# Cross attention on one core: scores in four strips of 32 rows, row sums from a column of ones

**Profile.** The page is one execution under the profiler, slowest core; times in us unless marked ns, Lnnn a source line. Parts: engine busy times, 40 slices in busy tenths (PEclk is TensorE's granted clock), DMA queues, the critical chain, the costliest instruction groups (busy, mean ns, idle before and its releaser), DMA issues. The chain is left out here.

```text
span 1001.8 us, 16829 instructions
## 1 busy us (share of the span) xinstructions
PE 819.9 (82%) x5227; PEld 710.8 (71%) x5243; DVE 656.8 (66%) x1256; ACT 437.0 (44%) x1101; POOL 488.6 (49%) x399
## 2 busy tenths in 40 slices
PE   4315899999996169999999970599759799999996
PEld 3114788888885069999999970377557677777775
DVE  7985565665653459999999966678757633433333
ACT  4643555555561135655555541588625122212210
POOL 3744743433433556556556538545260744444442
PEclk9757999999996579999999995699859899999999
DMA  4014000000005447777777713000021111111101
GB/s 175 0 24 141 1 2 1 0 0 0 0 1 189 178 138 205 219 207 210 217 205 215 211 48 110 1 1 0 2 64 49 37 56 37 55 44 48 55 0 42
DMA packets 40454, 79.82 MB, mean 80 GB/s; under 512 B 5984, under 2 KB 20448, under 8 KB 40416
## 3 DMA queue, kind: packets, MB, share of 16 engines
q1 hardware_dynamic: 33968, 70.57, 23.6%
q10 hardware_dynamic: 4912, 4.59, 1.3%
q0 software_dynamic: 1536, 4.20, 1.3%
HBM read 68.33 MB, written 11.01 MB: 79 GB/s over the span
## 5 line engine op out<-in xcount | busy, mean ns | idle before, releaser
L84 POOL TENSOR_TENSOR c_w_lo<-c_w,c_w_hi 128x512 fp32r<-128x512 f32 x105 | 140.0, 1334 | 97.2 <-ACT c_w_hi L959 96.0
L84 POOL TENSOR_TENSOR e_h_lo<-e_hid,e_h_hi 128x512 fp32r<-128x512 f32 x48 | 64.8, 1349 | 137.1 <-DVE e_h_hi L1982 137.1
L91 PE MATMUL gu_ps<-xT_hi,c_w_hi 128*128 128x256 f32 x420 | 121.1, 288 | 1.4 <-DVE xT_lo L84 1.4
L92 PE MATMUL gu_ps<-xT_lo,c_w_hi 128*128 128x256 f32 x420 | 119.7, 285 | 0.0
L93 PE MATMUL gu_ps<-xT_hi,c_w_lo 128*128 128x256 f32 x420 | 119.7, 285 | 0.0
L1975 DVE TENSOR_TENSOR e_gated<-e_ring,e_silu 128x512 f32<-128x512 f32 x40 | 27.7, 691 | 115.3 <-PE e_ring L93 115.3
L84 DVE TENSOR_TENSOR c_w_lo<-c_w,c_w_hi 128x256 fp32r<-128x256 f32 x105 | 99.9, 952 | 3.2 <-ACT c_w_hi L959 3.2
L959 ACT ACTIVATE c_w_hi<-c_w 128x768 fp32r<-128x768 f32 x105 | 88.0, 840 | 9.1 <-ACT ys L968 9.1
L1759 ACT ACTIVATE e_silu<-e_ring 128x512 f32<-128x512 f32 x40 | 24.0, 599 | 154.9 <-PE e_ring L93 154.9
L690 POOL TENSOR_TENSOR probs_n<-probs,rinv 128x512 f32<-128x512 f32 x32 | 33.3, 1041 | 107.1 <-DVE rinv L758 107.1
L91 PEld LDWEIGHTS gu_ps<-xT_hi,c_w_hi 128*128 128x128 f32 x420 | 81.6, 194 | 1.8 <-DVE xT_lo L84 1.8
(11 more groups left out here) (311 smaller groups left out, 2466.0 us busy)
## 6 DMA issues: line engine op xcount, KB each, us to landing
c_w<-in_pack SPq DMA_DIRECT2D x105, 384.0 KB, 3.5
pack<-in_pack SPq DMA_DIRECT2D x24, 448.0 KB, 3.3
x_slots<-zeros SPq DMA_DIRECT2D x4, 960.0 KB, 7.8
xs<-x_slots SPq DMA_DIRECT2D x15, 256.0 KB, 3.4
y_slots<-ys ACTq DMA_DIRECT2D x15, 256.0 KB, 3.5
w_stage<-in_wo SPq DMA_DIRECT2D x4, 512.0 KB, 5.3
x<-in_x SPq DMA_DIRECT2D x2, 512.0 KB, 4.9
a_stage<-in_wq SPq DMA_DIRECT2D x2, 512.0 KB, 8.5
```

Of the source, the lines that this page charges most:

```text
L84: return eng.tensor_tensor(out, x, high.bitcast(fp32), ALU.subtract)
L91: pe.matmul(out, sh, mh, start=first, stop=False, skip_group_check=True)
L92: pe.matmul(out, sh, ml, start=False, stop=False, skip_group_check=True)
```

**Starting point.**

| what | value |
|---|---|
| time, median of 3 runs (lowest to highest) | 1005.56 us (1003.51 to 1005.74) |
| span of the profiled execution | 1001.8 us |
| busy over the span: Tensor, its weight loads | 819.9 us, 710.8 us |
| busy over the span: Vector, Scalar, GpSimd | 656.8 us, 437.0 us, 488.6 us |
| 661 to 681 us, within the loop: Tensor busy, granted clock | 20.00 of 20.00 us, 1.00 |
| the same stretch: Vector, Scalar, GpSimd busy | 16.39 us, 16.68 us, 11.21 us |
| first and last start of a score product | 641.3 us, 710.9 us |

**Task.**

```python
q = _w8a8_linear(x, wq, bq).reshape(B, N, H, D).transpose(0, 2, 1, 3)
k = (cond @ wk.T + bk).reshape(B, L, H, D).transpose(0, 2, 1, 3)
v = (cond @ wv.T + bv).reshape(B, L, H, D).transpose(0, 2, 1, 3)
scores = jnp.einsum('bhnd,bhld->bhnl', q, k) * inv_sqrt_d + mask[:, None]
attn = jax.nn.softmax(scores, axis=-1)
o = jnp.einsum('bhnl,bhld->bhnd', attn, v)
o = o.transpose(0, 2, 1, 3).reshape(B, N, C)
return _w8a8_linear(o, wo, bo)
```

**Change tried.** Head pairs instead of whole halves: the 128 partitions of the query and key tiles hold eight heads of 16 rows, thus four strips of 32 rows with two heads in each. A score product now uses one strip (32 rows of both operands, at its own place in the array) and 256 columns: two copies of the keys, each with the other head's rows zeroed. A group is one strip, with its two heads of either half of the model's columns, and has a PSUM bank of its own. Strips are issued in twos, taking turns. The values get a 17th column of ones per head, so the mix gives the row sum beside the 16 output columns; the exponentials write no sums, and the reciprocal is taken from the mix. Scalar copies the turned probabilities of all groups. The second turn of the queries stands ahead of the first scores.

```diff
--- before.py
+++ after.py
@@ -1221,7 +1221,10 @@
 HG = 4
 GROUPS = H1 // HG
 HPB = P // HD1
-STRIDE = P + HD1
+WIDTH = HPB * (HD1 + 1)
+STRIDE = WIDTH + HD1 + 1
+STRIPS = 4
+PAIR = 2
 
 
 def cross_stage(nc, k, io):
@@ -1235,16 +1238,16 @@
         yqT = m.sb("d_yqT", [P, CB, T], bf16)
         bias_row, bias_col = m.sb("bias_row", [P, C]), m.sb("bias_col", [P, CB])
         identb = m.sb("d_identb", [P, P], bf16)
-        head_mask = m.sb("head_mask", [P, HPB])
+        head_mask = m.sb("head_mask", [P, PAIR])
         mask = m.sb("d_mask", [P, B, P])
         q1T = m.sb("q1T", [P, CB, T])
         qb = [m.sb(f"qb{i}", [P, CB, P]) for i in range(2)]
-        kz = [m.sb(f"kz{i}", [P, H1, P]) for i in range(2)]
+        kz = [m.sb(f"kz{i}", [P, CB, PAIR, P]) for i in range(2)]
         vz = [m.sb(f"vz{i}", [P, CB, HPB * STRIDE]) for i in range(2)]
         sm = [m.sb(f"sm{g}", [P, HG, P]) for g in range(GROUPS)]
         probs = [m.sb(f"d_probs{g}", [P, HG, P]) for g in range(GROUPS)]
         pT = [m.sb(f"d_pT{g}", [P, HG, P]) for g in range(GROUPS)]
-        negmax, rsum, rinv = (m.sb(n, [P, 2, H1]) for n in ("d_negmax", "d_rsum", "d_rinv"))
+        negmax, rinv = (m.sb(n, [P, 2, H1]) for n in ("d_negmax", "d_rinv"))
         warm = m.sb("d_warm", [P, 1])
         banks = [m.ps(f"d_bank{i}", [P, 512]) for i in range(8)]
         half = lambda i: banks[i][:, :].bitcast(bf16)
@@ -1259,7 +1262,8 @@
         qb_done, kz_done, vz_done = s("qb"), s("kz"), s("vz")
         s_made, sm_done, max_done, exp_done, rinv_done = s("s_made"), s("sm"), s("max"), s("exp"), s("rinv")
         pT_made, o_made, o_out = s("pT_made"), s("o_made"), s("o_out")
-        pT_out = [s(f"pT_out{i}") for i in range(2)]
+        pT_out, ones_set = s("pT_out"), s("ones_set")
+        score_banks, turn_banks, mix_banks = (banks[0], banks[1], banks[4], banks[5]), banks[2:4], banks[6:8]
         warm_done, inv_done, divided = s("warm"), s("inv"), s("divided")
         bias_done, r_made, r_scaled, x3_done = s("bias"), s("r_made"), s("r_scaled"), s("x3")
         x3_stats = s("x3_stats")
@@ -1343,26 +1347,21 @@
                 def exps(it, par, g):
                     act.wait_ge(max_done, GROUPS * it + g + 1)
                     wait_past(act, pT_made, GROUPS * (it - 1) + g + 1)
-                    if g == 0:
-                        wait_past(act, rinv_done, it - 1)
                     for h in range(HG):
                         n = HG * g + h
-                        t = act.activation(probs[g][:, h, :], sm[g][:, h, :], ACT.Exp, bias=negmax[:, par, n:n + 1],
-                                           accum_out=rsum[:, par, n:n + 1])
-                        t.then_inc(exp_done, 1)
+                        act.activation(probs[g][:, h, :], sm[g][:, h, :], ACT.Exp, bias=negmax[:, par, n:n + 1]).then_inc(exp_done, 1)
 
                 def pT_copy(it, g):
                     act.wait_ge(pT_made, GROUPS * it + g + 1)
                     wait_past(act, o_made, GROUPS * (it - 1) + g + 1)
-                    act.activation(pT[g][:, :, :], banks[2 + g % 2][:, :].rearrange("p (h s) -> p h s", h=HG), ACT.Copy)\
-                        .then_inc(pT_out[1], 1)
+                    act.activation(pT[g][:, :, :], turn_banks[g % 2][:, :].rearrange("p (h s) -> p h s", h=HG), ACT.Copy).then_inc(pT_out, 1)
 
                 def step(it, par, last):
                     for g in range(GROUPS):
                         exps(it, par, g)
-                        if g == 2:
-                            pT_copy(it, 1)
-                        if g == 0 and not (isinstance(it, int) and it == 0):
+                        if g:
+                            pT_copy(it, g - 1)
+                        elif not (isinstance(it, int) and it == 0):
                             pT_copy(it - 1, GROUPS - 1)
 
                 sequences(act, step)
@@ -1407,50 +1406,58 @@
                 turn_q(0)
                 project(0, 2, q_made)
 
-                def scores(it, par, g):
-                    if g == 0:
-                        pe.wait_ge(qb_done, it + 1)
-                        pe.wait_ge(kz_done, 2 * (it + 1))
-                    wait_past(pe, sm_done, GROUPS * it + g - 1)
-                    pe.matmul(banks[g % 2][:, :], qb[par][:, g // 2, :],
-                              kz[par][:, HG * g:HG * (g + 1), :].rearrange("p h s -> p (h s)"), start=True, stop=True).then_inc(s_made, 1)
+                def scores(it, par, first):
+
+                    pe.wait_ge(qb_done, it + 1)
+                    pe.wait_ge(kz_done, it + 1)
+                    wait_past(pe, sm_done, GROUPS * (it - 1) + first + 2)
+                    for c in range(CB):
+                        for g in range(first, first + 2):
+                            rows = slice(32 * g, 32 * (g + 1))
+                            t = pe.matmul(score_banks[g][:, PAIR * P * c:PAIR * P * (c + 1)], qb[par][rows, c, :],
+                                          kz[par][rows, c, :, :].rearrange("p j s -> p (j s)"), start=True, stop=True,
+                                          tile_position=(32 * g, 0), skip_group_check=True)
+                            if c == CB - 1:
+                                t.then_inc(s_made, 1)
 
                 def turn_p(it, g):
                     pe.wait_ge(exp_done, H1 * it + HG * (g + 1))
-                    wait_past(pe, pT_out[g % 2], GROUPS // 2 * it + g // 2)
+                    wait_past(pe, pT_out, GROUPS * it + g - 1)
                     for h in range(HG):
-                        t = pe.transpose(banks[2 + g % 2][:, P * h:P * (h + 1)], probs[g][:, h, :], k.ident[:, :])
+                        t = pe.transpose(turn_banks[g % 2][:, P * h:P * (h + 1)], probs[g][:, h, :], k.ident[:, :])
                     t.then_inc(pT_made, 1)
 
                 def mix(it, par, g):
                     if g == 0:
                         pe.wait_ge(vz_done, it + 1)
                         wait_past(pe, o_out, it - 1)
-                    pe.wait_ge(pT_out[g % 2], GROUPS // 2 * it + g // 2 + 1)
-                    c = g // 2
+                    pe.wait_ge(pT_out, GROUPS * it + g + 1)
                     for h in range(HG):
-                        j = HG * (g % 2) + h
-                        t = pe.matmul(banks[4 + par][:, P * c:P * (c + 1)], pT[g][:, h, :], vz[par][:, c, P * j:P * (j + 1)],
-                                      start=(j == 0), stop=(j == HPB - 1))
+                        c, j = h // PAIR, PAIR * g + h % PAIR
+                        t = pe.matmul(mix_banks[par][:, WIDTH * c:WIDTH * (c + 1)], pT[g][:, h, :], vz[par][:, c, WIDTH * j:WIDTH * (j + 1)],
+                                      start=(g == 0 and h == 0), stop=(g == GROUPS - 1 and h == HG - 1), skip_group_check=True)
                     t.then_inc(o_made, 1)
 
-                pe.wait_ge(qT_out, CB)
+                turn_q(1)
+                pe.wait_ge(qT_out, 2 * CB)
                 scores(0, 0, 0)
-                scores(0, 0, 1)
-                turn_q(1)
+                scores(0, 0, 2)
 
                 def step(it, par, last):
 
-                    for g in range(GROUPS):
-                        if g < GROUPS - 2:
-                            scores(it, par, g + 2)
-                        elif not last:
-                            scores(it + 1, 1 - par, g + 2 - GROUPS)
-                        turn_p(it, g)
-                        if g:
-                            mix(it, par, g - 1)
-                        elif not (isinstance(it, int) and it == 0):
-                            mix(it - 1, 1 - par, GROUPS - 1)
+                    turn_p(it, 0)
+                    if not (isinstance(it, int) and it == 0):
+                        mix(it - 1, 1 - par, GROUPS - 1)
+                    if not last:
+                        scores(it + 1, 1 - par, 0)
+                    turn_p(it, 1)
+                    mix(it, par, 0)
+                    turn_p(it, 2)
+                    mix(it, par, 1)
+                    if not last:
+                        scores(it + 1, 1 - par, 2)
+                    turn_p(it, 3)
+                    mix(it, par, 2)
 
                 sequences(pe, step)
                 mix(B - 1, 1, GROUPS - 1)
@@ -1483,16 +1490,17 @@
                 deviations(1)
                 for i in range(2):
                     pool.memset(vz[i][:, :, :], 0.0).then_inc(vz_set, 1)
+                for i in range(2):
+                    pool.wait_ge(vz_set, i + 1)
+                    pool.memset(vz[i][:, :, :].rearrange("p c (j x) -> p c j x", x=STRIDE)[:, :, :, HD1:HD1 + 1], 1.0).then_inc(ones_set, 1)
                 deviations(2)
                 pool.wait_ge(consts_in, 64)
 
                 def heads(f, par):
 
-                    wait_past(pool, s_made, 4 * (f - 1))
-                    for c in range(CB):
-                        pool.tensor_tensor(kz[par][:, HPB * c:HPB * (c + 1), :],
```

(44 more changed lines are left out.)

**Effect.** Change in run time: -0.52%.

The changed kernel took 999.62 us (median of four runs, 998.95 to 1000.22), the kernel before 1004.68 us in the runs beside it. The ratio is 0.9948, with a 95% interval of 0.9933 to 0.9962: 5.1 us faster, 3.8 to 6.7.

A forecast was written before the change was run, and what follows sets the result against it. TensorE was taken to bound the loop: 8.76 to 7.56 us per sequence, 9.6 us over eight, less about 1.5 at the start and 0.2 for the reciprocal, stated as about 7.5 us; forecast 998.0 us, range 994 to 1004.

The forecast's parts named there:

- Tensor bounds the loop: Loop over eight sequences: TensorE sets the pace, 8.76 us per sequence before; Scalar stays just below at 7.1 us.
- The pairing of strips: Score products in the loop: two strips side by side cut a group's scores from 0.86 to 0.50 us.
- The start: Before the first scores: waiting for the second turn of the queries costs about 1.5 us more.
- The reciprocal behind the last mix: End of the loop: the reciprocal now taken after the last mix costs 0.2 us.
- The way to slower: Loop scores: strips run one after another, scores stay 0.86, a sequence 9.0, kernel near 1009 us; slower given 0.07.

**Why the prediction was right.**

**The main cause.** The cross attention's loop is paced by Tensor, and score products on two strips of 32 rows run side by side. Eight pieces of 256 columns took 1.06 us on two strips, 1.92 us when all of them were put on the same strip, and 1.73 us over all 128 rows. In the trace's single records pieces on two strips start in twos, 0.21 us from pair to pair; on one strip, or over all rows, they start one by one, 0.216 us apart. A sequence took 7.89, 9.60 and 8.91 us, and the kernel 0.9948, 1.0086 and 0.9989 of the time before. The strips alone thus give 1.02 us per sequence; the wider mix takes back 0.15 us, and 8.76 us per sequence became 7.89: 7.0 us over eight sequences. The start of the loop gave part of it back, and 5.1 us are left by the medians.

**Tensor bounds the loop: right.** The rival, that Scalar's relief gave the gain, was taken alone: the kernel before with exponentials that write no sums kept 8.77 us per sequence. In the kernel after, a copy of Scalar's waits 0.44 us for Tensor's turn. Scalar, put at 7.1 us per sequence, was busy for 6.8 to 7.0 of 7.89.

**The pairing of strips: right in kind, slightly too good in size.** The prediction put a group's scores at 0.50 us: 0.43 for perfect pairing and a little for the two pieces of each product, which follow one another. Measured, two groups took 1.06 us. That is four pieces of 0.213 us on each strip, 0.85, and 0.2 us more at the two ends, where the first pair holds Tensor for 0.32 us and the last for 0.30. Around a stretch of strips the mix before it took 1.03 us to the next start where it otherwise took 0.93, and the turn behind it 0.50 and not 0.43. So going from the whole array to strips and back costs 0.2 us within the stretch and about 0.17 around it; for the latter the prediction had nothing. With that the loop saved 7.0 us where 9.6 had been put. The order is of no account: with one strip's pieces issued before the other's, the eight took 1.07 us. The Trainium skill ("TensorE: Matmul & The Clock Gate", Part 3: Packing small matmuls) says that products in distinct row groups run concurrently; the trace agrees, with 1.06 against 1.92 us. The same part of the Trainium skill says that products start and end strictly in program order. Eight pieces in 1.07 us with one strip's four issued first do not fit that: by that rule the second strip's first piece could not start before the fourth of the first strip, 3 x 0.213 = 0.64 us in, and the whole would take about 1.5 us (an estimate from these rows). In that run too the records start in twos, 0.01 us apart, where two pieces on the same strip start 0.216 us apart. Here the measurement decides.

**The start: the term was mis-sized, and two terms were missing.** It was put at 1.5 us lost, for moving the second turn of the queries ahead of the first scores.

- The move cost 2.2 us: from the last projection to the first exponential 8.44 us instead of 6.23. With the turn put back behind the scores it was 4.69 us, and the kernel took 0.9926 of the time before; part of that is a clock that was up for a while there, which the edit is not shown to have caused.
- Missing, in favour: GpSimd's key copies fell to a quarter of the elements, 1.05 us where 3.81 had stood, and Vector's row normalisation beside them fell from 3.88 to 1.44 us, 2.4 us off the way to the loop; it began 0.3 us later in the stage, though. The Trainium skill ("SBUF — State Buffer", Summary: rules for kernel authors) says that in some of their modes Vector and GpSimd block each other, the second to issue waiting for the first. The traces agree. Before, two normalisations of 256 columns stood each beside a copy of GpSimd's, took 1.98 us each and ended 0.15 us after their copies. In the kernel after, the first stood beside the one shorter copy, took 1.12 us and again ended 0.15 us after it; the second, with GpSimd done, took 0.40 us.
- Missing, against: with the new order and shorter scores, Tensor was busy 2.71, 2.20 and 2.53 of 4 us in three stretches from 640 us on, and its clock stayed at 1.2 GHz until 656 us, where the kernel before had 0.91 of the clock in the 4 us from 644 us on. The first sequence took 11.0 us. With six products that nobody reads put in the gaps the clock was up by 648 us, the first sequence took 7.93 us, and the loop's part of the stage fell from 67.6 to 64.0 us: 3.5 us were lost to the clock. Gaps are not shown to be the only reason. With every score product on the same 32 rows Tensor was busy for 4.00 of 4 us in three windows from 644 us on, and the clock stayed at 0.50; with products over all 128 rows, busy from 645.05 us on, it had 0.70 of the clock in the window from 648 us. What the narrow products did to the clock and what the gaps did stays open.

So 7.0 saved in the loop, 2.4 on Vector less the 0.3, less 2.2 for the move and 3.5 for the clock, make 3.4 us; the profiled stage is 3.3 us shorter, and the other stages are equal in the two traces. The reciprocal behind the last mix (0.26 us, put at 0.2) is within these. The medians say 5.1 us; the two profiled executions are 3.4 us apart, so what parts the two figures is the spread among executions of one kernel. The prediction had 7.5 us, though its terms, 9.6 less 1.5 and 0.2, make 7.9. That the time came within 2 us of the forecast is in part luck: Vector's gain, which it did not foresee, paid for more than half of the clock's loss, which it did not foresee either.

**The way to slower** was that strips run one after another, at 9.0 us per sequence and 1009 us. When all strips were made the same one, a sequence took 9.60 us and the kernel 1013.51 us. The mechanism was priced low. The pieces themselves took what they take over all 128 rows, 0.216 us; missing from the price was the way from the whole array to a strip and back, 0.69 us per sequence (9.60 against 8.91).

**What to carry to other kernels.**

When an engine paces a loop, its own columns are the price list: products that use a quarter of the rows pay off only if neighbours on other rows are in flight with them, and a run with all of them on the same rows shows it at once. Before trusting a steady-state sum, walk through the first pass of the loop at the clock that the profile grants there: work that was taken off Tensor, or moved, can go with a clock that stays low, and here that gave back half of what the loop had won. What fills a gap may matter: the products that helped here went over all 128 rows, and a Tensor kept busy with products on 32 rows stayed at 1.2 GHz. Work that is made shorter on one engine can also free its neighbour, as GpSimd's shorter copies freed Vector.

**What the runs showed of the hardware.**

- Four strips overlap as well as two. At the start of the loop, with the clock at 0.50, 16 pieces on four strips took 2.20 us in the kernel after, hardly longer than 8 pieces on two strips at the same clock (2.08 us); on one strip 16 pieces took 7.19 us. The loop, which issues its strips in twos, does not use this. Issued in fours, a sequence would have one stretch of strips less, 1.06 + 0.17 or about 1.2 us (an estimate from these rows, not run); at 6.7 us Tensor would then be below Scalar's 6.8 to 7.0.
- The order in which strips are issued did not matter for eight pieces: 1.06 us in turns, 1.07 us one strip after the other.
- A float32 piece of 256 columns on 32 rows was no quicker than over 128 rows: 0.216 us from start to start in both. Eight took 1.92 against 1.73 us, the difference being at the two ends of the stretch.
- Busy time alone did not raise the clock: Tensor busy for 4.00 of 4 us in three windows, mostly on one strip, stayed at 0.50.
- Vector's normalisation of 256 columns took 0.40 us with GpSimd idle, and beside GpSimd's copies it ended 0.15 us after the copy each time (1.12 and 1.98 us).
- Products that nobody reads made the kernel faster: six of them, 0.9889 of the time before with them and 0.9948 without.
